# The first block's k kept position-major, with its maximum from partial maxima; silu as one ScalarE operation

## What was changed

k is no longer transposed. While VectorE empties the 8 sets of k, it also takes, from each of the two banks of a set, the maximum over y (16 reductions). After set 19 TensorE transposes these partial maxima with two products; VectorE takes the maximum over x, and multiplies the result with a mask so that each row holds only its own channels; after set 21 two products with a mask of equal parity sum over the rows, so that each partition gets the maxima of its image for all pairs and channels. ScalarE copies them out of PSUM. GpSimd subtracts them from k for four pairs ahead of its masks of v, VectorE for the other four behind the last set, and ScalarE takes exp of k in place. The sum over positions comes out of the context product, by the column of ones that ring_v has for each image, so the product has 66 columns in place of 64, into bank 2 or 3 in turn. silu is one ScalarE activation in place of tanh and a VectorE product, and the factor 0.5 in the projection's weights goes. Waits on the semaphores that are gone are dropped or replaced.

```diff
         rings = sb("rings", [P, 5, 2, PC])
         ring_a, ring_b, ring_c, ring_d, ring_e = (rings[:, n] for n in range(5))
+        kmax = rings[:, 0].rearrange("p s n -> p (s n)").rearrange("p (i c) -> p i c", i=PAIRS)
+        kmax_rows = rings[:, 2].rearrange("p s n -> p (s n)")
...
             return slice(QC * n, QC * (n + 1))
+        def shifted_k(i):
+            k = cpos[1][:, i]
+            return k, k, kmax[:, i].unsqueeze(1).broadcast_to([P, XL, C])
+        def ctx_sums(i):
+            return bank[2 + i % 2][:, 0:2 * (QC + 1)].rearrange("p (b c) -> p b c", b=2)
         def heads_q(n):
...
                 gn_scale(2 + c, 2 * i0, 2 * (i1 - i0))
+            pool.wait_ge(s_kmo, 2)
+            for i in range(POOL_SUBS):
+                k, same, most = shifted_k(i)
+                g.tensor_tensor(out=k, in0=same, in1=most, op=ALU.subtract).then_inc(s_ksp, 1)
             pool.wait_ge(s_ce, NS)
...
+            def k_maxima_out():
+                for h in range(2):
+                    act.wait_ge(s_kmb, h + 1)
+                    a.copy(kmax[:, :, h * C // 2:(h + 1) * C // 2].rearrange("p i (k c) -> p i k c", c=CG),
+                           bank[1 - h].rearrange("p (k i c) -> p i k c", k=CG, i=PAIRS)).then_inc(s_kmo, 1)
             def k_exp(i):
-                act.wait_ge(s_kn, i + 1)
-                if i >= 2:
-                    act.wait_ge(s_kt, i - 1)
-                for b in range(2):
-                    n = 2 * i + b
-                    last = a.activation(image(ring_a[:, i % 2, :], b), image(bank[0][:, :], b), ACT.Exp,
-                                        bias=kneg[:, n:n + 1], accum_out=ksum[:, n:n + 1])
-                last.then_inc(s_ke, 1)
+                if i < POOL_SUBS:
+                    act.wait_ge(s_ksp, i + 1)
+                else:
+                    act.wait_ge(s_ksv, i - POOL_SUBS + 1)
+                k = cpos[1][:, i]
+                a.activation(k, k, ACT.Exp).then_inc(s_ke, 1)
...
                 a.copy(q_slot(i), bank[1][:, :]).then_inc(s_qc, 1)
-            def k_out(i):
-                act.wait_ge(s_kt, i + 1)
-                if i >= 2:
-                    act.wait_ge(s_cx, i - 1)
-                a.copy(ring_c[:, i % 2, :], bank[2][:, :]).then_inc(s_kp, 1)
-            def tanh(i):
+            def silu(i):
                 act.wait_ge(s_o, i + 1)
                 if i >= 2:
                     act.wait_ge(s_pr, i - 1)
-                a.activation(ring_d[:, i % 2, :], bank[4][:, :], ACT.Tanh, scale=0.5).then_inc(s_th, 1)
+                a.activation(ring_d[:, i % 2, :], bank[4][:, :], ACT.Silu).then_inc(s_sl, 1)
...
                 a.copy(half0[:, i, :], bank[7][:, :]).then_inc(s_half, 1)
-            k_exp(0)
-            for step in range(FRONT1 + PAIRS + 4):
+            k_maxima_out()
+            for i in range(POOL_SUBS):
+                k_exp(i)
+            for step in range(1, FRONT1 + PAIRS + 4):
                 if 0 <= step - 5 < PAIRS:
                     z_normed(step - 5)
                 if 0 <= step - 3 < PAIRS:
-                    tanh(step - 3)
+                    silu(step - 3)
                 if 0 <= step - 1 < PAIRS:
-                    k_out(step - 1)
                     q_out(step - 1)
-                if 1 <= step < PAIRS:
-                    k_exp(step)
+                if step == 1:
+                    for i in range(POOL_SUBS, PAIRS):
+                        k_exp(i)
                 n = step - FRONT1
...
                 v.tensor_reduce(mask_c[:, :], ident[:, :].rearrange("p (j o) -> p o j", o=CG), op=ALU.add, axis=AX.X)
+                v.tensor_reduce(two_rows[:, :], ident[:, :].rearrange("p (m b) -> p m b", b=2), op=ALU.add, axis=AX.X)
                 link(v.tensor_reduce(mask_b[:, :], ident[:, :].rearrange("p (h y b) -> p b h y", h=XH, b=2),
                                      op=ALU.add, axis=AX.XY))
+                v.tensor_copy(same_image[:, :, :], mask_b[:, :].unsqueeze(1).broadcast_to([P, P // 2, 2]))
                 for e in range(2):
...
                     else:
                         last = v.transpose(to[:, :, :, g * CG:(g + 1) * CG], frm[:, 0:B * HH])
+                    if TS <= n < 2 * TS:
+                        last = v.tensor_reduce(kmax_y[:, g * B:(g + 1) * B].rearrange("p (i b) -> p i b", b=2),
+                                               frm[:, 0:B * HH].rearrange("p (i y b) -> p i b y", i=PAIRS, b=2),
+                                               op=ALU.max, axis=AX.X)
                 last.then_inc(s_ce, 1)
...
                 v.reciprocal(qsum[:, n], qsum[:, n]).then_inc(s_qr, 1)
-            def k_max(i):
-                dve.wait_ge(s_kx, i + 1)
-                v.tensor_reduce(kneg[:, 2 * i:2 * i + 2],
-                                bank[0][:, :].rearrange("p (n y b) -> p b n y", b=2, y=HH),
-                                op=ALU.max, axis=AX.XY, negate=True).then_inc(s_kn, 1)
+            def k_maxima():
+                dve.wait_ge(s_kmt, 1)
+                link(v.tensor_reduce(kmax_c[:, :, :], bank[0][:, 0:2 * P].rearrange("p (h x c) -> p h c x", h=2, c=CG),
+                                     op=ALU.max, axis=AX.X))
+                size = [P, 2, P // 2, CG]
+                v.tensor_tensor(kmax_rows.rearrange("p (h m c) -> p h m c", h=2, c=CG),
+                                kmax_c[:, :, :].unsqueeze(2).broadcast_to(size),
+                                two_rows[:, :].unsqueeze(1).unsqueeze(3).broadcast_to(size), ALU.mult).then_inc(s_kmm, 1)
...
                 if m >= 0 and m % 2 == 0 and m // 2 < NQ:
                     q_sum(m // 2)
-                if n == K_AT:
-                    k_max(0)
+                if n == KMAX_AT:
+                    k_maxima()
+            dve.wait_ge(s_kmo, 2)
+            for i in range(POOL_SUBS, PAIRS):
+                k, same, most = shifted_k(i)
+                v.tensor_tensor(k, same, most, ALU.subtract).then_inc(s_ksv, 1)
             def ctx_mask(i):
-                dve.wait_ge(s_ke, i + 1)
-                link(v.reciprocal(krec[:, 2 * i:2 * i + 2], ksum[:, 2 * i:2 * i + 2]))
                 dve.wait_ge(s_cx, i + 1)
+                link(v.reciprocal(krec[:, 2 * i:2 * i + 2], ctx_sums(i)[:, :, QC]))
                 if i >= 2:
                     dve.wait_ge(s_o, i - 1)
                 for b in range(2):
                     last = v.scalar_tensor_tensor(
-                        out=by_quarter(ctxm[:, i % 2, b, 0:C]), in0=over_quarters(bank[3][:, b * QC:(b + 1) * QC]),
+                        out=by_quarter(ctxm[:, i % 2, b, 0:C]), in0=over_quarters(ctx_sums(i)[:, b, 0:QC]),
                         scalar=krec[:, 2 * i + b:2 * i + b + 1], in1=by_quarter(mask16[:, :]),
                         op0=ALU.mult, op1=ALU.mult)
                 last.then_inc(s_cm, 1)
-            def silu(i):
-                dve.wait_ge(s_th, i + 1)
-                v.scalar_tensor_tensor(out=ring_d[:, i % 2, :], in0=ring_d[:, i % 2, :], scalar=1.0,
-                                       in1=bank[4][:, :], op0=ALU.add, op1=ALU.mult).then_inc(s_sl, 1)
...
                 if 0 <= step - 2 < PAIRS:
                     ctx_mask(step - 2)
-                if 0 <= step - 3 < PAIRS:
-                    silu(step - 3)
                 if step == 2:
                     dve.wait_ge(s_wt, 3)
                     v.tensor_copy(wpt[:, :, :].rearrange("p t c -> p (t c)"), bank[6][:, 0:2 * C]).then_inc(s_wte, 1)
-                if 1 <= step < PAIRS:
-                    k_max(step)
                 if step == GN1[0][2]:
                     gn_variance_of_lot(0)
                 if 0 <= n + 1 < PAIRS:
                     if n + 1 == 0:
-                        dve.wait_ge(s_kx, PAIRS)
+                        dve.wait_ge(s_cx, PAIRS)
                         dve.wait_ge(s_kq, PAIRS)
...
                                 last.then_inc(s_grp, 1)
-            def k_transpose(i):
-                pe.wait_ge(s_ke, i) if i else pe.wait_ge(s_ce, K_FREE)
-                transposes(bank[0], lambda xl: cpos[1][:, i, xl]).then_inc(s_kx, 1)
+            def k_maxima_transpose():
+                pe.wait_ge(s_ce, K_FREE)
+                for h in range(2):
+                    last = t_.transpose(tile(bank[0], h), tile(kmax_y, h), ident[:, :])
+                last.then_inc(s_kmt, 1)
+            def k_maxima_back():
+                pe.wait_ge(s_kmm, 1)
+                for h in range(2):
+                    product(bank[1 - h], same_image[:, :, :].rearrange("p m b -> p (m b)"),
+                            kmax_rows[:, h * PC:(h + 1) * PC]).then_inc(s_kmb, 1)
             def q_transpose(i):
                 pe.wait_ge(s_qc, i) if i else pe.wait_ge(s_qn, NQ)
+                if i == 0:
+                    pe.wait_ge(s_kmo, 2)
                 transposes(bank[1], lambda xl: cpos[0][:, i, xl]).then_inc(s_kq, 1)
             for n in range(NS):
                 if n == 2:
                     pe.wait_ge(s_wte, 2)
                 conv(n, K0)
```

(56 more changed lines are left out.)

## The computation

```python
x = chan_ln(gn(x), g_norm)
q, k, v = (depthwise3x3(conv1x1(x, w1), dw) for w1, dw in ((q_w1, q_dw), (k_w1, k_dw), (v_w1, v_dw)))
# 8 heads of 16 channels, n = 256 positions
q = softmax(q, axis=channels of the head) * 16 ** -0.5
k = softmax(k, axis=positions)
ctx = einsum('bnd,bne->bde', k, v)
out = silu(einsum('bnd,bde->bne', q, ctx))
x = x + chan_ln(conv1x1(out, out_w), g_out)
```

## The kernel as it stood

| | |
|---|---|
| time, median of 3 runs | 284.4 us (283.49 to 285.09) |
| span of the profiled execution | 280.5 us |
| busy: TensorE / its weight loads | 245.6 us (88%) / 190.2 us (68%) |
| busy: VectorE | 189.1 us (67%) |
| busy: ScalarE | 156.3 us (56%) |
| busy: GpSimd | 112.2 us (40%) |
| chain that ended last, share of the span | PE 38%, DVE 2%, ACT 1%, POOL 1% |

### One profiled run, no edit

The page is one execution under the profiler, slowest core; times in us unless marked ns, Lnnn a source line. Parts: engine busy times, 40 slices in busy tenths (PEclk is TensorE's granted clock), DMA queues, the critical chain, the costliest instruction groups (busy, mean ns, idle before and its releaser), DMA issues. The chain is left out here.

```text
span 280.5 us, 12239 instructions
## 1 busy us (share of the span) xinstructions
PE 245.6 (88%) x5253; PEld 190.2 (68%) x5253; DVE 189.1 (67%) x542; ACT 156.3 (56%) x381; POOL 112.2 (40%) x215
## 2 busy tenths in 40 slices
PE   0369999889999899996979989989899999899993
PEld 0255666577787787784756777757689999566761
DVE  5681777668997578998857655540205988867774
ACT  2167686697984478786483176333453347813320
POOL 8385244459586546736432153301121221343100
PEclk9999999999999999999999999999999999999999
DMA  7810097575100200000082814771445410002212
GB/s 215 178 37 23 0 211 181 125 168 127 33 5 18 60 4 2 0 4 2 4 184 45 202 30 99 167 190 33 123 130 153 142 40 4 2 2 78 77 54 95
DMA packets 18309, 22.77 MB, mean 81 GB/s; under 512 B 4416, under 2 KB 10560, under 8 KB 18256
## 3 DMA queue, kind: packets, MB, share of 16 engines
q1 hardware_dynamic: 16576, 21.42, 30.9%
q10 hardware_dynamic: 1680, 0.58, 1.0%
HBM read 5.64 MB, written 4.29 MB: 35 GB/s over the span
## 5 line engine op out<-in xcount | busy, mean ns | idle before, releaser
L1207 PE MATMUL bank<-cin,tband 64*32 64x240 f32 (+5 forms) x2632 | 81.3, 396 | 2.3 <-issue 1.6
L1207 PEld LDWEIGHTS bank<-cin,tband 64*32 64x32 f32 x2632 | 69.4, 106 | 12.7 <-issue 5.3
L689 ACT ACTIVATE tband<-tband,row_edge 128x96 f32<-128x96 f32 (+1 forms) x96 | 32.0, 395 | 20.7 <-POOL tband L519 19.9
L963 DVE STREAM_TRANSPOSE cin<-bank 128x768 f32<-128x768 f32 x32 | 31.1, 977 | 18.2 <-PE bank L1207 17.9
L1203 PE MATMUL bank<-ident,rings 128*128 128x128 f32 x192 | 32.6, 297 | 7.2 <-ACT rings L649 2.2
L1203 PEld LDWEIGHTS bank<-ident,rings 128*128 128x128 f32 x192 | 23.1, 150 | 21.9 <-issue 11.1
L1015 DVE STREAM_TRANSPOSE cpos<-bank 64x256 f32<-64x256 f32 x56 | 25.1, 448 | 15.7 <-PE bank L1207 14.9
L570 POOL TENSOR_SCALAR ring_v<-cpos,mask_b 128x512 f32<-128x512 f32 x30 | 20.8, 708 | 32.2 <-PE bank L1207 18.7
L519 POOL TENSOR_TENSOR tband<-taps,pw 128x160 f32<-128x160 f32 x24 | 10.6, 460 | 43.0 <-PE bank L1207 43.0
L639 ACT ACTIVATE rings<-bank,ln_b,ln_s 128x128 f32<-128x128 f32 x64 | 24.1, 460 | 6.4 <-POOL ln_b L490 6.4
L1207 PE MATMUL bank<-w0t,rings 128*32 128x192 f32 x512 | 25.9, 352 | 0.7 <-ACT rings L662 0.7
(11 more groups left out here) (128 smaller groups left out, 420.0 us busy)
## 6 DMA issues: line engine op xcount, KB each, us to landing
cin<-cin SPq DMA_DIRECT2D x32, 192.0 KB, 4.0
cin<-cin SPq DMA_DIRECT2D x34, 128.0 KB, 3.1
xin<-in_x_dram SPq DMA_DIRECT2D x4, 512.0 KB, 6.2
q_rows<-rings SPq DMA_DIRECT2D x16, 128.0 KB
out_dram<-rings SPq DMA_DIRECT2D x16, 128.0 KB, 1.7
cin<-cin SPq DMA_DIRECT2D x16, 64.0 KB, 2.0
cpos<-q_rows SPq DMA_DIRECT2D x4, 256.0 KB, 3.3
cpos<-q_rows SPq DMA_DIRECT2D x8, 128.0 KB, 3.6
```

What stands on the lines that cost most here:

```text
L689: last = a.activation(dst[:, :, 1 + e], dst[:, :, 0], ACT.Copy, scale=row_edge[:, e:e + 1])
L963: v.transpose(cin[:, :, 2 * n, i // 2, :, o:o + QN // 2], ps[:, :, 0:UC].rearrange("p l (s c) -> p s l c", c=CG)).then_inc(s_cin, 1)
L1207: return t_.matmul(dst, stationary, moving, start=start, stop=stop, skip_group_check=True)
```

## Forecast, written ahead of the run

It took VectorE as tightest engine in mid-convolution and the later chain as carrying changes to the end. First context 5 us later, steps 8 us less, last silu 0.7 less: about -3.7 us, so 280.7 us, range 276.8 to 285.2.

## Timing with the edit

Slower: a run takes 1.3% more time than it did.

The changed kernel took 288.43 us (median of 4 runs, 286.39 to 289.23) against 284.53 us for the kernel before (283.49 to 285.09): the ratio is 1.0134, 95% interval 1.0087 to 1.0181. The forecast was 280.7 us.

What follows compares the result with a forecast made beforehand.

Steps and rivals of the forecast that it cites:

- VectorE is the tightest engine in the middle of the convolution: First convolution, 72 to 84 us: VectorE, not TensorE, is tightest, busy 11.56 of 12 us against 10.98.
- The ring of four pairs of banks absorbs about half of VectorE's added work: First convolution: set banks hide about half of 5.8 us of maxima and 1.5 us of masking; end 3 to 4 us later.
- The first context some 5 us late in all: Convolution to first context: later convolution end plus partly hidden serial products, copies and subtractions delay the first context some 5 us.
- the sum: Change up to the second block: 5 us later start, 8 us less in steps, 0.7 us less behind; about -3.7 us.
- 3.2 us a step, 8 us less over seven steps: First to last context: seven steps average 3.2 us in place of 4.35, since engines lose work; 8 us less.
- 0.7 us behind the last context: Behind the seven steps: the last silu gets shorter, 0.7 us less.
- The other side: Convolution to last context: full 6 to 7 us delay, subtractions add 4, steps save only 7; near 287 us; slower 0.17.

## Afterwards

### Why the prediction was wrong

**The main cause.** The maximum of k, in its new form, costs more than the position-major k gives back. With every step of that maximum left out the kernel took 276.7 us, 0.978 of the kernel before; with it 288.4 us, 1.013 of it. The maximum thus costs 10.0 us (0.0353 x 284), against 6.2 us (0.0219 x 284) that come back. With the maxima taken but not subtracted the kernel took 283.0 us, 1.001 of before: by these times 6.4 of the 10 us are the partial maxima and their spreading and 3.6 the subtractions. By the traces, counted from the end of the last set of q, they are 4.7 and 5.1 us. The times fix each part to no better than about 2 us, so which of the two is larger stays open.

**VectorE is the tightest engine in the middle of the convolution: right.** In the kernel before it was busy for 11.56 of 12 us there, and each of the 16 maxima over y that the change gives it took 0.39 us, against 0.36 estimated.

**The ring of four pairs of banks absorbs about half of VectorE's added work, so the convolution ends 3 to 4 us later: mis-sized, 5.5 us.** From the end of the last set of q, where the maxima begin, to the end of the last set of all it takes 28.3 us in place of 22.8. VectorE's added work is some 7.8 us: 6.2 us of maxima over y, 0.39 for the maximum over x and 1.22 for the masking. So 2.3 us of it were hidden, not half. With the maxima over 2 of the 16 y, VectorE had 3.8 us less to do and the stretch was 2.3 us shorter; with no maximum at all it took 23.7 us. A ring of buffers hides a delay only as far as the slower engine has idle time left to catch up. In the kernel before, VectorE waited for TensorE for 0.3 us in the sets of k and for 2.5 us in the sets of v, together somewhat more than was hidden; in the changed kernel it had no such wait there until it had emptied all but two sets, at 95.6 us.

**The first context some 5 us late in all: wrong, 9.3 us counted from the end of the last set of q (10 us on the traces' own clocks).** Besides the 5.5 us of the convolution, the first context came 5.5 in place of 1.6 us behind the last set, 3.9 us more, where the forecast left some 1.5 us. GpSimd's four subtractions were put at 3.9 us and took 5.42. The first two took 1.28 and 1.27 us before VectorE began its own at 99.7 us, so half of the 1.93 us of the larger form was too little by itself, and why is open; the fourth, beside VectorE's, took 1.71. VectorE's four took 4.83 us, while a product of twice the elements took VectorE 1.22 us by itself in the same kernel. GpSimd's first six masks behind them took 5.47 us, against 4.04 without subtractions. With all subtractions moved to VectorE the time was 288.6 us, no better: the first context came 2.1 us nearer to the last set, but the second only 0.7 us.

**A cost that the sum did not have: the clock.** TensorE waits for 4.97 us ahead of the first context and is then granted 0.52 of its clock from 105 to 110 us, for most of them the lower of its two levels, 1.2 GHz; the first context took 1.11 in place of 0.67 us. With four products in that wait whose result nobody reads, the clock stayed at 1.00 and the seven steps took 26.16 in place of 27.52 us. In the kernel's time this gain is not confirmed: 286.5 us, but with the same ratio to before, 1.014 against 1.013. The Trainium skill, "TensorE: Matmul & The Clock Gate", section "What's actually happening", has the clock set by how busy the array is, with these two levels; the traces agree.

**3.2 us a step, 8 us less over seven steps: wrong, 2.9 us less (27.52 in place of 30.46), the largest miss.** The steps took 3.93 us on average, 3.74 with no low clock. Only the two steps ahead of the first layer norm, 3.18 and 2.98 us, went as forecast. The sum had counted each engine's work (VectorE's 3.5 us), not the loop between engines. The timeline of the changed kernel shows that loop once around (start, us):

```profile
112.48 0.67 PE L1231 MATMUL bank<-ring_v,cpos 128*32 128x66 f32 x32
...
113.27 1.36 POOL L588 TENSOR_SCALAR ring_v<-cpos,mask_b 128x512 f32<-128x512 f32 x2 [1.61 <-PE bank L1231]
114.61 0.20 POOL L503 TENSOR_SCALAR lnw<-lmv 128x4 f32<-128x4 f32 x1
...
116.57 1.50 ACT L661 ACTIVATE rings<-bank,ln_b,ln_s 128x128 f32<-128x128 f32 x4 [2.21 <-POOL ln_b L508]
...
118.13 0.66 PE L1227 MATMUL bank<-ident,rings 128*128 128x128 f32 x4 [1.41 <-ACT rings L661]
...
120.61 0.67 PE L1231 MATMUL bank<-ring_v,cpos 128*32 128x66 f32 x32
```

From one context to the next but one it is context, mask of v, layer norm, its scaling, transpose, projection, attention and context: 8.13 us for these two steps, in which the busiest engine, TensorE, has 6.72 us of work. With the layer norm ahead of the mask on GpSimd the seven steps took 25.61 in place of 27.52 us, so this loop does hold the steps; the run's time did not fall (288.3 us), because the reordering also made the second block's first group norm wait.

**0.7 us behind the last context: right in kind, short in size.** The second block's front follows 3.06 in place of 4.49 us behind the last context, 1.4 us less.

**The other side came close, in part by luck.** The forecast's way to a loss had VectorE's load delay the convolution by its whole 6 to 7 us, GpSimd's subtractions add 4 us behind it, and the loop of masked v, layer norm and transpose hold the steps to a gain of 7; then near 287 us. It names the stretches that failed, and 3.9 us behind the last set is what came. But the convolution ended 5.5 us later and the steps gave back 2.9 us, so its 287 us is near 288.4 only in part for the right reasons. Against the forecast's 5 - 8 - 0.7 = -3.7 us the traces, counted from the end of the last set of q, have 9.3 - 2.9 - 1.4 = +5.0 us, and the medians +3.9. Of the 8.7 us between forecast and traces the late first context makes 4.3, the steps 5.1, and the last term -0.7.

### What to carry to other kernels

Work that is moved ahead of a pipeline onto an engine already busy for 11.56 of 12 us is mostly paid: here 5.5 of 7.8 us. Look for the idle time in which that engine could catch up before booking a ring of buffers as cover. A pipeline's step is no shorter than the busiest engine's work, nor than the loop of waits through all engines divided by the steps it spans; here the loop held the steps, and taking work off single engines gave 2.9 of the 8 us expected. Before spreading a new operation over two engines, compare what each takes alone and beside the other. When two traces are compared, start from the last point up to which both kernels do the same: equal work here reached that point up to 3.3 us apart.

### What the runs showed of the hardware

VectorE and GpSimd slowed each other. GpSimd's masks of 128x512 took 0.69 us each where no subtraction ran, 1.48 to 1.64 beside VectorE's when all eight were there, and 0.69 again once these were over. VectorE's subtraction of 128x512, two inputs from SBUF, took 1.55 and 1.75 us beside GpSimd's subtractions and 0.83 on average beside masks alone; by itself it would take about 0.61, an estimate, half of the 1.22 us product. The Trainium skill, "SBUF — State Buffer", section "Who interferes with whom", states that GpSimd's one pair of ports is VectorE's second pair, so that VectorE's instructions with two inputs from SBUF and GpSimd's that read SBUF contend for it; these durations agree with that in kind.

A wait of 4.97 us on TensorE cost more than the wait: the granted clock fell to 0.52 and the following step took 4.04 in place of 2.69 us. With a wait of 1.19 us there, where the maxima were not subtracted, the clock was 1.00 throughout.

silu as one activation brought a second load of ScalarE's tables, 1.28 us at 108.06 us, where the kernel before has one load in all, at 5.4 us. It cost nothing here: the attention's products, for which silu waits, ran until 109.37 us.
